# A gated quantized attention product and feed-forward layer: one context chunk centered on another engine, and two chunks of the second batch multiplied in turns

## The chip, the cores and the metric

One core of a Trainium2 chip runs the whole program. The metric is the device time of one execution in microseconds (us), lower is better; where several runs are named it is their median.

## What is computed

The reference, cut to what matters (B = 2 batches, 1024 rows of x, 2048 columns, a context of 2048 x 2048 per batch, all float32):

```
def fake_quant(x, scale, zp):
    q = jnp.clip(jnp.round(x / s + z), 0, 255)
    return (q - z) * s

x = x + tanh(g_xattn) * matmul(fake_quant(layernorm(x)), fake_quant(ctx))
y = layernorm(x)
y_ei = concat([y[..., :1638], -4 * y[..., 1638:]])
x = x + tanh(g_ffn) * scale * (y_ei @ kernel)        # kernel is 0 or 1
```

## The kernel before

**Staging.** x of one batch lies in X as 8 tiles of 128 rows. The first product works on whole numbers: a row tile is normalized (LN1), rounded to 0..255, centered (the zero point taken off) and turned, which gives A1T; the context is scaled to 0..255 into cq and centered into A2. A2 has two slots. Each holds one chunk, 512 columns of the context, as 8 granules of 2 x 128 context rows. Chunks are numbered C = 0 to 3 for the first batch and 4 to 7 for the second, granules g = 8C to 8C+7. Chunk C lies in slot C % 2, so it can be centered only when all groups of chunk C-2 are multiplied and its column sums are taken.

**First product.** `product1(b, c, m)` is a group: 16 matmuls of 128x512 (L921) that give one PSUM bank Y, for row tile m and chunk c of batch b. Four banks go round: a group waits until the group four before it has been taken (`y_taken`, L917). `g1` gives a group its number. VectorE takes each bank into X (`take1`, L1225). The column sums of a chunk correct for the zero points: acc gathers the granules of a chunk (GpSimd for chunks 1 to 3 in `pool_sums`, L610; VectorE for 4 to 7 in `ctx_sum`, L1180), and `column_sums` (L938) sums it over partitions with two matmuls. VectorE scales the result (`scale_corr`, L1200) and adds it to X (`pre`, L1215). PE's order stands in `first_groups` for chunks 0 and 1 of the first batch, where both are interleaved; everything else goes chunk by chunk.

**Where granules are scaled and centered.** ScalarE scales all granules (`ctx_scale`, L701). Centering: VectorE (`centered`, L1165) for chunk 0 and chunk 2, GpSimd (`pool_center`, L590) for chunk 1, ScalarE (`ctx_center`, L706) for chunk 3 and later. The function `a2(n)` names the semaphore that counts the n-th centered granule, by the engine that does it.

**Second product.** It multiplies the LN2 tiles with the kernel matrix in 16-bit high and low parts. Pairs of tiles go through a seven-product scheme (`product_s`, L1027): its operands are made by VectorE and ScalarE, turned by the DMA into XT or A1T, and its packed weights come from eight steps of `pack_t` (L1369 to L1381) on VectorE, placed beside takes of the first product. In the first batch, four tiles go through the plain `product2` (L957). While product2 runs, chunks 4 and 5 are centered, and LN1 of the second batch's tiles 0 to 5 is done (its tiles are numbered 8 to 15). Tiles 14 and 15 come last: their rounding (`u_round`, L1131) stands among VectorE's takes of chunk 4, and their turned halves are waited for by PE at groups (0, 6) and (0, 7) of the second batch.

**Second batch, chunks 4 and 5.** VectorE's list is written out by hand: takes of chunk 4 by `groups(1, 0, ...)`, then scale_corr, then for each tile of chunk 5 pre, the sums and packing steps that `beside_packing` hangs on that tile, and the take. `beside_chunk(C)` gives tile 0 the zeroing of acc, tile 1 the sums of the first two granules of chunk C = 6, and tiles 2 to 7 one granule each. The two lines that tie chunk 6 to the groups of chunk 4:

```
def a2_free(C):
    if C >= 2:
        act.wait_ge(y_ready, a2_users_done(C - 2))
        act.wait_ge(*summed_up(C - 2))
```

Each engine works through its own list in order.

Of the kernel before, what the change touches and what calls it, by code (L numbers as in the profile page):

```python
# [6 lines left out]
def gated_quant_ffn_kernel(nc, x, ctx_in, scalars, kw, out):  # L7
# [23 lines left out]
    MT = S // P  # L31
    KT = K // P
    W = 512
    NC = D // W
    UK = W // P
    GK = 2
    NG = KT // GK
# [11 lines left out]
    PLAIN = 2 * EARLY  # L49
# [9 lines left out]
    with st:  # L59
# [6 lines left out]
        def sem(name):  # L66
            return st.enter_context(nc.semaphore(name))
# [91 lines left out]
        def pc(i):  # L159
            return par[:, i:i + 1]  # L160
# [19 lines left out]
        a2_first = sem("a2_first")  # L180
        a2_ready = sem("a2_ready")
# [13 lines left out]
        a2_pool = sem("a2_pool")  # L195
# [12 lines left out]
        y_ready = sem("y_ready")  # L208
# [23 lines left out]
                  6: [((12, q),) for q in range(NC)], 7: [((13, q),) for q in range(NC)]}  # L232
        first_groups = [(0, 0), (0, 1), (0, 2), (1, 2), (1, 0), (1, 1), (0, 3), (0, 4), (1, 3), (0, 5), (1, 4), (0, 6),
                        (0, 7), (1, 5), (1, 6), (1, 7)]
        PE_TURNS = 3
        flipped = corr[:, 2:4, :].rearrange("p c n -> p (c n)").bitcast(BF16).rearrange("p (t q) -> p t q", q=P)
        ident = a1[:, 0, 0:P]

        def g1(b, c, m):

            if b == 0 and c < 2:
                return first_groups.index((c, m))
            return b * (2 * MT - PLAIN) * NC + c * MT + m

        def g2(b, m, q):

# [2 lines left out]
        def a2_users_done(C):  # L249

            b, c = divmod(C, NC)
            return g1(b, c, MT - 1) + 1
# [4 lines left out]

        def a2(n):

            if isinstance(n, int) and n <= 3 * NG:  # L260
                return (a2_pool, n - NG) if NG < n <= 2 * NG else (a2_first, n if n <= NG else n - NG)
            return (a2_ready, n - 3 * NG)

        def summed_up(C):

            if C == 0:
                return (corr_raw, 1)
            return (acc_pool, (NG - 1) * C) if C < NC else (acc_ready, NG * (C + 1 - NC))
# [92 lines left out]
        def _(sp):  # L361
# [21 lines left out]
            def turn_tile(L):  # L383

                sp.wait_ge(a1_ready, units(L) + 1)
                sp.dma_start_transpose(A1T[:, :, L, :], aw[L % 2]).then_inc(a1_turned[L % 2], 16)
# [18 lines left out]
            for name in ("x0 g0 g1 g2 g3 x1 g4 g5 g6 g7 x2 g8 g9 x3 g10 g11 x4 g12 g13 g14 g15 x5 x6 x7").split():  # L405
                (load_x if name[0] == "x" else load_ctx)(int(name[1:]))
            for L in range(PE_TURNS, MT):
                turn_tile(L)
# [270 lines left out]
        def _(act):  # L679
# [7 lines left out]
            def ctx_scale(g, s):  # L687

                if in_far(g):
                    act.wait_ge(far_arrived[g % ROUND - NEAR], 16 * (g // ROUND + 1))  # L690
                    src = staged(g)
                else:

                    act.wait_ge(ctx_arrived[s], 16 * (g // ROUND + 1) if isinstance(g, int) and g < 2 * ROUND
                                else (g - s) * 4 + (16 - 4 * 2 * FAR))
                    src = stage[:, s]
                ahead = 8 if isinstance(g, int) and g < 2 * ROUND else 4
                if not isinstance(g, int) or g >= ahead:

                    act.wait_ge(*a2(g - ahead + 1))  # L700
                nc.scalar.activation(cq(g, s), src, ACT.Relu, bias=pc(Z2), scale=pc(R2)).then_inc(c_scaled, 1)  # L701
# [13 lines left out]
            def scale(*gs):  # L715
                for g in gs:
                    ctx_scale(g, g % 4)
# [15 lines left out]
            def tile_center(L):  # L733

                act.wait_ge(u_rounded, L + 1)
                if L >= 2:

                    act.wait_ge(a1_turned[L % 2], a1_turns(L))
                    act.wait_ge(beta_ready, L - 1)
                nc.scalar.activation(aw[L % 2], xq[:, L % 2], ACT.Identity, bias=pc(N1),  # L740
                                     accum_out=rs1[:, L % 2, 0:1]).then_inc(a1_ready, 1)
# [67 lines left out]
            scale(12, 13, 14, 15)  # L809
            for L in range(3, MT):  # L810
                tile_center(L)
            scale(*range(16, 28))
            quantized(3)
            act.wait_ge(t_packed, 5)
            t_convert(0, "T2")
# [59 lines left out]
            n = EARLY * NOP  # L875
# [23 lines left out]
        def _(pe):  # L899
# [129 lines left out]
                last.then_inc(s_ready, 1)  # L1029

            for b in range(B):
                for c in range(2 if b == 0 else 0, NC):
                    for m in range(MT):
                        product1(b, c, m)
                        if m == 0 and b * NC + c > NC:
                            column_sums(b * NC + c)
                        if b == 0 and (c, m) in ((2, 3), (3, 0)):
                            column_sums(c)

                if b == 0:  # L1040
                    for i in range(EARLY):
                        for k in range(NOP):
                            for j in range(2):
                                product_s(i, k, j)
                    for m in range(PLAIN, MT):
                        for q in range(NC):
                            product2(m, q)
                            if m == 6 and q == 1:
                                column_sums(NC)
# [8 lines left out]
        def _(dve):  # L1058
            n = [0]
# [96 lines left out]
            def centered(*gs):  # L1156

                for g in gs:
                    C, j = divmod(g, NG)
                    if j == 0 and C == 2:  # L1160

                        dve.wait_ge(y_ready, a2_users_done(0))
                        dve.wait_ge(*summed_up(0))
                    dve.wait_ge(c_scaled, g + 1)
                    ts(A2[:, C % 2, j * GK:(j + 1) * GK, :], cq(g, g % 4), pc(N2), None, ALU.add)\  # L1165
                        .then_inc(a2_first, 1)
# [35 lines left out]
            def pre(b, c, m):  # L1202


                first, end = PRE_SPANS[b][c]
                dve.wait_ge(corr_ready, b * NC + end)
                dve.wait_ge(beta_ready, b * MT + m + 1)
                if b == 0 and c < NC - 1:
                    dve.wait_ge(y_taken, max(g1(b, i, m) for i in range(first, end)) + 1)
                elif first < c:  # L1210

                    dve.wait_ge(y_taken, g1(b, c - 1, m) + 1)
                xs = X[:, m, first * W:end * W]
                cs = corr[:, first:end, :].rearrange("p c n -> p (c n)")
                nc.vector.scalar_tensor_tensor(xs, xs, beta[:, m:m + 1], cs, ALU.add, ALU.add)\  # L1215
                    .then_inc(pre_ready, 1)

            def take1(b, c, m):

                y = g1(b, c, m)  # L1220
                if c in PRE_SPANS[b] and (b or c == NC - 1):
                    dve.wait_ge(pre_ready, b * PRES[0] + MT * sorted(PRE_SPANS[b]).index(c) + m + 1)
                dve.wait_ge(y_ready, y + 1)
                xs = X[:, m, c * W:(c + 1) * W]
                nc.vector.scalar_tensor_tensor(xs, Y[y % 4][:, :], pc(AL), xs, ALU.mult, ALU.add)\  # L1225
                    .then_inc(y_taken, 1)
# [26 lines left out]
            def groups(b, c, ms, beside=lambda m: None):  # L1253


                ms = list(ms)
                if c in PRE_SPANS[b]:
                    pre(b, c, ms[0])
                for m, after in zip(ms, ms[1:] + [None]):
                    beside(m)  # L1260
                    if after is not None and c in PRE_SPANS[b]:
                        pre(b, c, after)
                    take1(b, c, m)
# [21 lines left out]
            def first_takes(*places):  # L1285
                for i in places:
                    take1(0, *first_groups[i])
# [42 lines left out]
            betas(7)  # L1330
            first_takes(7)
            first_takes(8, 9, 10, 11, 12)
            centered(*range(2 * NG, 3 * NG))
            first_takes(13)
            scale_corr(0)
            scale_corr(1)

            def pres(c, *tiles):
                for m in tiles:
                    pre(0, c, m)  # L1340

            pres(1, 0)
            first_takes(14)
            pres(1, 1, 2)
            first_takes(15)
            pres(1, 3, 4)
            take1(0, 2, 0)
            pres(1, 5, 6)
            take1(0, 2, 1)
            pres(1, 7)  # L1350
            take1(0, 2, 2)
            take1(0, 2, 3)

            def pack_t(i, step):

# [250 lines left out]
            for q in range(NC):  # L1606
                u_round(2 * MT - 1, q, 1, MT - 1)
            row_beta(2 * MT - 1, MT - 1, 1)
            groups(1, 0, range(3, MT))
            scale_corr(NC)  # L1610
            scale_corr(NC + 1)

            def beside_packing(C, steps):
                sums = beside_chunk(C)

                def beside(m):
                    sums(m)
                    if m in steps:
                        pack_t(1, steps[m])
                return beside  # L1620

            groups(1, 1, range(MT), beside_packing(6, {1: 0, 3: 1, 5: 2, 7: 3}))
            scale_corr(NC + 2)
            groups(1, 2, range(MT), beside_packing(7, {1: 4}))

# [20 lines left out]
            for i in range(EARLY + 1, ALL):  # L1646
                more, n, T = i < ALL - 1, (i + 1) * NOP, tile_of(i, 0)
# [55 lines left out]
```

## Time and profile before

| | |
|---|---|
| median of 3 runs | 670.61 us |
| the three runs | 670.61, 669.28, 672.05 us |
| the profiled execution, its own time | 669.4 us |
| its span, first to last instruction | 667.7 us |
| granted TensorE clock, mean | 0.997 |
| busy: TensorE matmul | 643.8 us (96%) |
| busy: VectorE, ScalarE, GpSimd | 483.8, 284.7, 188.4 us |

Times inside the execution are counted from the span's start. PE is TensorE, DVE VectorE, ACT ScalarE, POOL GpSimd, SP the queue that issues DMAs.

### The profile page before, as it was taken

Reading aid. Unit: us, or ns where it says so; the run is one execution under the profiler, and the core shown is the slowest. Engines: PE = TensorE matmul, PEld = TensorE weight load, DVE = VectorE, ACT = ScalarE, POOL = GpSimd, SP = SyncE. Lnnn points to the kernel's source line nnn. Section 1 sums busy time; section 2 is a strip of 40 time slices with the busy share of each in tenths; the row PEclk is TensorE's granted clock in tenths of the full one; section 3 lists DMA queues with packets and bytes.
Section 4 is the critical chain, followed back from the end, with each engine's and each line's share of the span. In section 5 each row is a group of like instructions: output and inputs, shape, how many; then the busy total and the mean of one; then the engine's idle time right before and its main releaser. Section 6 shows DMA issues by size and latency. Waiting matters only on the chain. (4 is left out here: it accounts for less than half of the span.)

```text
span 667.7 us, 8431 instructions
## 1 busy us (share of the span) xinstructions
PE 643.8 (96%) x3078; PEld 295.3 (44%) x3078; DVE 483.8 (72%) x726; ACT 284.7 (43%) x293; POOL 188.4 (28%) x251
## 2 busy tenths in 40 slices
PE   3979989999999999999999999999999999999997
PEld 3534434444444444444444444444444444444443
DVE  4996499997987986577625569959888998655131
ACT  4765464184923145547645183646661311111000
POOL 1377586422324340111101000002241624123121
PEclk9989999999999999999999999999999999999999
DMA  8999972035177979798996364001556677736103
GB/s 304 401 340 254 280 245 97 1 60 98 32 140 191 274 204 266 193 217 198 310 208 157 59 233 127 1 1 31 98 95 124 159 170 121 184 63 169 53 0 127
DMA packets 156634, 104.90 MB, mean 157 GB/s; under 512 B 133808, under 2 KB 133808, under 8 KB 152624
## 3 DMA queue, kind: packets, MB, share of 16 engines
q1 hardware_dynamic: 156448, 104.35, 60.9%
q8 instruction: 25, 0.41, 0.3%
q14 instruction: 17, 0.14, 0.1%
q10 hardware_dynamic: 144, 0.00, 0.0%
HBM read 54.53 MB, written 16.78 MB: 107 GB/s over the span
## 5 line engine op out<-in xcount | busy, mean ns | idle before, releaser
L921 PE MATMUL Y<-A,A1T 128*128 128x512 bf16 x1024 | 225.6, 381 | 7.6 <-issue 2.9
L921 PEld LDWEIGHTS Y<-A,A1T 128*128 128x128 bf16 x1024 | 99.5, 98 | 131.5 <-issue 9.3
L957 PE MATMUL Y<-KW,XT 128*128 128x512 fp8e4 x512 | 111.0, 380 | 0.1
L620 POOL TENSOR_TENSOR X<-X,A 128x512 f32<-128x512 f32 x48 | 70.2, 1482 | 134.7 <-DVE A L1443 73.6
L1100 DVE BATCH_NORM_STATS2 bn<-X 128x6 f32<-128x512 f32 x128 | 78.9, 679 | 4.3 <-issue 4.1
L957 PEld LDWEIGHTS Y<-KW,XT 128*128 128x128 f16 x512 | 50.0, 98 | 60.8 <-issue 0.6
L1225 DVE SCALAR_TENSOR_TENSOR X<-Y,par,X 128x512 f32<-128x512 f32 x64 | 46.8, 745 | 18.4 <-PE Y L921 18.4
L701 ACT ACTIVATE cq<-stage,par 128x1024 uint8<-128x1024 f32 x44 | 52.6, 1228 | 17.6 <-DVE A L1165 11.0
L1027 PE MATMUL Y<-KW,XT 128*128 128x512 fp8e4 x256 | 56.1, 379 | 0.4 <-DMA XT<-hl 0.4
L576 POOL TENSOR_TENSOR w<-mv,par 128x1 f32<-128x1 f32 x16 | 5.0, 310 | 169.1 <-DVE mv L1104 169.1
L706 ACT ACTIVATE A<-cq,par 128x1024 bf16<-128x1024 uint8 x40 | 43.9, 1139 | 17.8 <-PE Y L921 17.2
L751 ACT ACTIVATE a<-uq,par 128x512 bf16<-128x512 uint8 x32 | 22.9, 716 | 64.9 <-DVE uq L1131 41.9
L1215 DVE SCALAR_TENSOR_TENSOR X<-X,beta,corr 128x512 f32<-128x512 f32 (+1 forms) x48 | 43.4, 916 | 0.7
L610 POOL TENSOR_TENSOR acc<-acc,A 128x1024 f16<-128x1024 f16 x18 | 43.0, 2389 | 2.6
L1027 PE MATMUL corr<-KW,XT 128*128 128x512 fp8e4 x192 | 42.1, 379 | 0.0
L1437 DVE SCALAR_TENSOR_TENSOR X<-corr,par,X 128x512 f32<-128x512 f32 x30 | 21.1, 741 | 26.5 <-PE corr L1027 26.3
L561 POOL TENSOR_TENSOR w<-mv,par 128x1 f32<-128x1 f32 x16 | 3.6, 222 | 124.9 <-DVE mv L1104 124.8
L1027 PEld LDWEIGHTS Y<-KW,XT 128*128 128x128 f16 x256 | 24.9, 98 | 30.9 <-DVE X L1225 0.9
L1027 PE MATMUL Y<-KW,A1T 128*128 128x512 fp8e4 x160 | 35.4, 380 | 0.0
L1437 DVE SCALAR_TENSOR_TENSOR X<-Y,par,X 128x512 f32<-128x512 f32 x30 | 21.4, 742 | 17.6 <-PE Y L1027 14.2
L1027 PEld LDWEIGHTS corr<-KW,XT 128*128 128x128 f16 x192 | 18.8, 98 | 22.6
L1027 PE MATMUL Y<-A1T 128*128 128x512 fp8e4 x128 | 28.3, 380 | 0.0
(128 smaller groups left out, 799.8 us busy)
## 6 DMA issues: line engine op xcount, KB each, us to landing
stage<-in_ctx SPq DMA_DIRECT2D x48, 512.0 KB, 6.0
X<-in_x SPq DMA_DIRECT2D x16, 1024.0 KB, 7.8
out<-X SPq DMA_DIRECT2D x15, 1024.0 KB, 5.0
KW<-in_ctx SPq DMA_DIRECT2D x16, 512.0 KB, 9.3
KW<-in_L_ffn_kernel SPq DMA_DIRECT2D x2, 2048.0 KB, 10.4
A1T<-a SPq DMA_TRANSPOSE x32, 4.9
out<-X SPq DMA_DIRECT2D x1, 512.0 KB, 2.6
out<-X SPq DMA_DIRECT2D x2, 256.0 KB, 2.5
```

What stands on the lines that cost most here:

```text
L610: gt(acc[:, :, :], granule(0) if j == 1 else acc[:, :, :], granule(j), ALU.add).then_inc(acc_pool, 1)
L620: gt(xs, xs, u_temp[:, j], ALU.add).then_inc(s_added, 1)
L701: nc.scalar.activation(cq(g, s), src, ACT.Relu, bias=pc(Z2), scale=pc(R2)).then_inc(c_scaled, 1)
L706: nc.scalar.activation(A2[:, slot, bass.ds(j * GK, GK), :], cq(g, s), ACT.Identity, bias=pc(N2)).then_inc(a2_ready, 1)
L751: nc.scalar.activation(a1[:, q % 2], uq[:, q % 2], ACT.Identity, bias=pc(N1), accum_out=rs1[:, p, q:q + 1]).then_inc(a1_ready, 1)
L921: last = nc.tensor.matmul(Y[y % 4][:, :], A1T[:, t, m, :], A2[:, C % 2, t, :], start=(t == 0), stop=(t == KT - 1))
L957: last = nc.tensor.matmul(Y[q % 4][:, :], XT[:, m % 2, t // UK, h, t % UK, :], KW[:, t, q * W:(q + 1) * W], start=(t == 0 and h == 0), sto ...
L1027: last = nc.tensor.matmul(bank, moved[:, h, t], rhs[:, t, j * W:(j + 1) * W], start=(t == 0 and h == 0), stop=(t == HU - 1 and h == 1))
L1100: last = nc.vector.bn_stats(bn[:, k, q], src[:, q * W:(q + 1) * W])
L1215: nc.vector.scalar_tensor_tensor(xs, xs, beta[:, m:m + 1], cs, ALU.add, ALU.add)\
L1225: nc.vector.scalar_tensor_tensor(xs, Y[y % 4][:, :], pc(AL), xs, ALU.mult, ALU.add)\
L1437: nc.vector.scalar_tensor_tensor(xs, bank_of(i, k, j), pc(AF), xs, ALU.mult, ALU.add)\
```

## The change

Centering of chunk 2 goes from VectorE to ScalarE, between the scaling of its last granule and the scaling of chunk 3's first; VectorE's corrections (`pres`) of tiles 0 to 7 are spread anew among its takes. In the second batch a new list `second_groups` sets the order of the 16 groups of chunks 4 and 5: six of chunk 4, two of chunk 5, and from there in turns, so that the groups of tiles 6 and 7 in chunk 4 come as the 9th and the 11th instead of the 7th and the 8th. VectorE's takes follow that order, and `column_sums(5)` follows (1, 0). Lines behind the change have higher numbers in the changed kernel (takes L1232, sums L1187, pre L1222, ctx_center L711).

```diff
+        second_groups = [(0, 0), (0, 1), (0, 2), (0, 3), (0, 4), (0, 5), (1, 0), (1, 1), (0, 6), (1, 2), (0, 7), (1, 3),
+                         (1, 4), (1, 5), (1, 6), (1, 7)]
...
-            return b * (2 * MT - PLAIN) * NC + c * MT + m
+            m += c * MT
+            if b == 1 and c < 2:
+                m = second_groups.index((c, m - c * MT))
+            return b * (2 * MT - PLAIN) * NC + m
...
-            if isinstance(n, int) and n <= 3 * NG:
-                return (a2_pool, n - NG) if NG < n <= 2 * NG else (a2_first, n if n <= NG else n - NG)
-            return (a2_ready, n - 3 * NG)
+            if isinstance(n, int) and n <= 2 * NG:
+                return (a2_pool, n - NG) if n > NG else (a2_first, n)
+            return (a2_ready, n - 2 * NG)
...
-            scale(*range(16, 28))
+            scale(*range(16, 24))
+            center(*range(16, 24))
+            scale(*range(24, 28))
...
             for b in range(B):
-                for c in range(2 if b == 0 else 0, NC):
+                for c, m in [] if b == 0 else second_groups:
+                    product1(b, c, m)
+                    if (c, m) == (1, 0):
+                        column_sums(NC + 1)
+                for c in range(2, NC):
                     for m in range(MT):
                         product1(b, c, m)
-                        if m == 0 and b * NC + c > NC:
+                        if m == 0 and b == 1:
                             column_sums(b * NC + c)
...
             first_takes(8, 9, 10, 11, 12)
-            centered(*range(2 * NG, 3 * NG))
-            first_takes(13)
             scale_corr(0)
             scale_corr(1)
...
-            pres(1, 0)
+            pres(1, 0, 1)
+            first_takes(13)
+            pres(1, 2, 3)
             first_takes(14)
-            pres(1, 1, 2)
+            pres(1, 4, 5)
             first_takes(15)
-            pres(1, 3, 4)
-            take1(0, 2, 0)
-            pres(1, 5, 6)
-            take1(0, 2, 1)
-            pres(1, 7)
-            take1(0, 2, 2)
-            take1(0, 2, 3)
+            pres(1, 6, 7)
+            for m in range(4):
+                take1(0, 2, m)
...
-            groups(1, 0, range(3, MT))
+            groups(1, 0, range(3, 6))
             scale_corr(NC)
             scale_corr(NC + 1)
...
-            groups(1, 1, range(MT), beside_packing(6, {1: 0, 3: 1, 5: 2, 7: 3}))
+            beside_second = beside_packing(6, {1: 0, 3: 1, 5: 2, 7: 3})
+            for c, m in second_groups[6:]:
+                if c:
+                    pre(1, 1, m)
+                    beside_second(m)
+                take1(1, c, m)
```

How the lists move, at the two places of which the prediction speaks. ScalarE in the first batch, from the scaling of chunk 2's last granule to the scaling of chunk 3's second half; before:

```order
L701 ACTIVATE XT<-KW,par 128x1024 [waits a2_pool,far_arrived7]
L701 ACTIVATE cq<-stage,par 128x1024 [waits a2_first,ctx_arrived0]
...
L706 ACTIVATE A2<-cq,par 128x1024 [waits c_scaled,acc_pool,y_ready]
L706 ACTIVATE A2<-cq,par 128x1024 [waits c_scaled] x3
L701 ACTIVATE cq<-stage,par 128x1024 [waits a2_ready,ctx_arrived0]
```

and in the changed kernel:

```order
L706 ACTIVATE XT<-KW,par 128x1024 [waits a2_pool,far_arrived7]
L711 ACTIVATE A2<-cq,par 128x1024 [waits c_scaled,corr_raw,y_ready]
L711 ACTIVATE A2<-cq,par 128x1024 [waits c_scaled] x3
L711 ACTIVATE A2<-XT,par 128x1024 [waits c_scaled] x4
L706 ACTIVATE cq<-stage,par 128x1024 [waits a2_ready,ctx_arrived0]
...
L711 ACTIVATE A2<-cq,par 128x1024 [waits c_scaled,acc_pool,y_ready]
L711 ACTIVATE A2<-cq,par 128x1024 [waits c_scaled] x3
L706 ACTIVATE cq<-stage,par 128x1024 [waits a2_ready,ctx_arrived0]
```

Eight centerings have come in ahead of the scaling of chunk 3; they were VectorE's.

VectorE in the second batch, from the take of group (0, 7) of chunk 4 to the take of group (1, 1) of chunk 5. The bank tells the group: groups numbered 0, 4, 8 go to Y0, 1, 5, 9 to Y1 and so on. Before ((0, 7) is Y3, (1, 0) Y0, (1, 1) Y1):

```order
L1225 SCALAR_TENSOR_TENSOR X<-Y3,par,X 128x512 [waits y_ready]
L1200 TENSOR_SCALAR corr<-corr,par 128x512 [waits corr_raw] x2
L1215 SCALAR_TENSOR_TENSOR X<-X,beta,corr 128x1024 [waits y_taken,beta_ready,corr_ready]
L1172 MEMSET acc 128x512 [waits corr_raw]
L1215 SCALAR_TENSOR_TENSOR X<-X,beta,corr 128x1024 [waits beta_ready,y_taken,corr_ready,acc_zeroed]
L1225 SCALAR_TENSOR_TENSOR X<-Y0,par,X 128x512 [waits y_ready,pre_ready]
L1180 TENSOR_TENSOR acc<-acc,A2 128x1024 [waits acc_ready,a2_ready] x2
L1369 TENSOR_SCALAR XT<-KW 128x4096 [waits t_packed]
L1215 SCALAR_TENSOR_TENSOR X<-X,beta,corr 128x1024 [waits y_taken,beta_ready,corr_ready]
L1225 SCALAR_TENSOR_TENSOR X<-Y1,par,X 128x512 [waits y_ready,pre_ready]
```

and in the changed kernel, from the take of (0, 5), the group numbered 5, on ((1, 0) is Y2, (1, 1) Y3, (0, 6) Y0, (1, 2) Y1, (0, 7) Y2):

```order
L1232 SCALAR_TENSOR_TENSOR X<-Y1,par,X 128x512 [waits y_ready]
L1207 TENSOR_SCALAR corr<-corr,par 128x512 [waits corr_raw] x2
L1222 SCALAR_TENSOR_TENSOR X<-X,beta,corr 128x1024 [waits y_taken,beta_ready,corr_ready]
L1179 MEMSET acc 128x512 [waits corr_raw]
L1232 SCALAR_TENSOR_TENSOR X<-Y2,par,X 128x512 [waits y_ready,pre_ready,acc_zeroed]
L1222 SCALAR_TENSOR_TENSOR X<-X,beta,corr 128x1024 [waits y_taken,beta_ready,corr_ready]
L1187 TENSOR_TENSOR acc<-acc,A2 128x1024 [waits acc_ready,a2_ready] x2
L1372 TENSOR_SCALAR XT<-KW 128x4096 [waits t_packed]
L1232 SCALAR_TENSOR_TENSOR X<-Y3,par,X 128x512 [waits y_ready,pre_ready]
L1232 SCALAR_TENSOR_TENSOR X<-Y0,par,X 128x512 [waits y_ready]
L1222 SCALAR_TENSOR_TENSOR X<-X,beta,corr 128x1024 [waits y_taken,beta_ready,corr_ready]
```

The two sums of chunk 6 stood four places behind the take of (0, 7). They now stand ahead of it, and ahead of the takes of (1, 1) and (0, 6) too.

## Rows read from the trace of the kernel before

**Rows 1.** The page: busy time, share of the span and instructions of each engine.
```profile
PE 643.8 (96%) x3078; PEld 295.3 (44%) x3078; DVE 483.8 (72%) x726; ACT 284.7 (43%) x293; POOL 188.4 (28%) x251
```

**Rows 2.** PE's waits: engine, line, released by, us, times, longest.
```profile
PE corr L967 <- ACT cq L701: 10.6, 1, 10.6
```

**Rows 3.** Timeline of PE, second batch: start, us, instruction, [idle before, released by].
```profile
356.78 24.34 PE L921 MATMUL Y<-A,A1T 128*128 128x512 bf16 x112
382.69 7.07 PE L921 MATMUL Y<-A,A1T 128*128 128x512 bf16 x32 [1.57 <-DMA A1T<-a]
...
390.03 27.79 PE L921 MATMUL Y<-A,A1T 128*128 128x512 bf16 x128
417.65 0.59 PE L938 MATMUL corr<-acc,ones 128*128 128x512 f16 x2
```

**Rows 4.** Timeline of PE, first batch, from 78 us.
```profile
78.27 12.04 PE L921 MATMUL Y<-A,A1T 128*128 128x512 bf16 x55
...
93.48 11.27 PE L921 MATMUL Y<-A,A1T 128*128 128x512 bf16 x50 [1.66 <-DVE A L1165]
104.58 0.59 PE L938 MATMUL corr<-acc,ones 128*128 128x512 f16 x2
105.02 17.43 PE L921 MATMUL Y<-A,A1T 128*128 128x512 bf16 x80
123.72 0.60 PE L938 MATMUL corr<-acc,ones 128*128 128x512 f16 x2 [1.28 <-POOL acc L610]
...
148.89 11.38 PE L1027 MATMUL Y<-KW,XT 128*128 128x512 fp8e4 x52 [0.39 <-DMA XT<-hl]
```

**Rows 5.** Timelines of DVE and ACT, first batch: centerings of chunks 2 and 3, last scaling.
```profile
83.22 10.20 DVE L1165 TENSOR_SCALAR A<-XT,par 128x1024 bf16<-128x1024 uint8 x4
77.57 1.24 ACT L701 ACTIVATE XT<-KW,par 128x1024 uint8<-128x1024 f32 x1 [3.81 <-DMA KW<-in_ctx]
94.66 4.25 ACT L706 ACTIVATE A<-cq,par 128x1024 bf16<-128x1024 uint8 x4
```

**Rows 6.** Timeline of POOL, first batch: the sums of chunk 3, in four windows.
```profile
105.26 2.13 POOL L610 TENSOR_TENSOR acc<-A 128x1024 f16<-128x1024 bf16 x1 [7.59 <-PE corr L938]
112.07 7.46 POOL L610 TENSOR_TENSOR acc<-acc,A 128x1024 f16<-128x1024 f16 x3
119.68 3.99 POOL L610 TENSOR_TENSOR acc<-acc,A 128x1024 f16<-128x1024 f16 x1
```

**Rows 7.** Timeline of DVE beside them: packing steps, take, pre, scale_corr.
```profile
115.22 2.33 DVE L1369 TENSOR_SCALAR stage<-KW 128x4096 uint16<-128x4096 uint16 x1
117.47 0.74 DVE L1225 SCALAR_TENSOR_TENSOR X<-Y,par,X 128x512 f32<-128x512 f32 x1
118.34 0.75 DVE L1215 SCALAR_TENSOR_TENSOR X<-X,beta,corr 128x512 f32<-128x512 f32 x1
119.01 2.67 DVE L1371 TENSOR_TENSOR XT<-stage,KW 128x4096 uint16<-128x4096 uint16 x1
...
125.74 0.75 DVE L1200 TENSOR_SCALAR corr<-corr,par 128x512 f32<-128x512 f32 x1
```

**Rows 8.** Timelines of ACT and DVE, second batch: centering and sums of chunk 6.
```profile
386.34 4.26 ACT L706 ACTIVATE A<-cq,par 128x1024 bf16<-128x1024 uint8 x4 [6.60 <-PE Y L921]
380.16 2.71 DVE L1225 SCALAR_TENSOR_TENSOR X<-Y,par,X 128x512 f32<-128x512 f32 x4
...
394.74 1.48 DVE L1180 TENSOR_TENSOR acc<-acc,A 128x1024 f16<-128x1024 f16 x2
396.13 1.22 DVE L1369 TENSOR_SCALAR XT<-KW 128x4096 uint16<-128x4096 uint16 x1
```

**Rows 9.** Windows of PE: start:end, us, busy (matmuls), granted clock, DMA share, GB/s.
```profile
36.99:39.20 2.21, 0.00 (x0) 1.00 1.10 424
39.20:42.50 3.30, 2.77 (x7) 0.50 1.01 419
91.81:93.48 1.67, 0.01 (x2) 1.00 0.59 205
```

More of the change, by code:

```diff
@@ L1159, in centered @@
                     C, j = divmod(g, NG)
-                    if j == 0 and C == 2:
-                        dve.wait_ge(y_ready, a2_users_done(0))
-                        dve.wait_ge(*summed_up(0))
                     dve.wait_ge(c_scaled, g + 1)
```

## The prediction

> **What bounds the kernel.** I read the page first: PE is busy for 643.8 of 667.7 us [rows 1], so the time is PE's work plus its waits. A change that removes no matmul can only add or remove waits of PE, or lower its clock. The waits view puts the longest, 10.6 us, at the start [rows 2]; the change does not touch it. I then read PE's timeline, where each gap shows with what ended it. The reader is to see four gaps in reach of the change: 1.66 us in the first group of chunk 2 and 1.28 us before chunk 3's column sums [rows 4], 0.39 us before the second product [rows 4], and 1.57 us in the second batch before tile 15's first group [rows 3]. Last come the timelines of the other engines around them, and the windows view for the clock.
>
> A matmul starts every (417.65 - 390.03) / 128 = 0.2158 us, so a group takes 3.45 us [rows 3]; column sums take 0.44 (105.02 - 104.58) [rows 4]. I count stalls from start to start, which is some 0.16 more than the printed idle time, since that is counted from the last matmul's end.
>
> **Part 1: chunk 2 centered on ScalarE.** Before, VectorE's last four centerings took 10.20 us, to 93.4 [rows 5], and PE waited for the last. ScalarE centers four granules in 4.25 us [rows 5]; it ends the last scaling of chunk 2 at 78.8 and would be done at 78.8 + 8 x 1.06 = 87.3. PE reaches chunk 2 at 78.27 + 48 x 0.2158 = 88.6, so it finds all granules. Its next column sums start at 78.27 + 112 x 0.2158 = 102.44 instead of 104.58 [rows 4]: **2.1 us gained**. The eight centerings cost ScalarE 8.5 us, hidden: its scaling of chunk 3, which had to follow VectorE's centerings one by one, now runs from 87.3 without stops and is centered by 105, while PE needs chunk 3 at 116.7. The loads that wait for this scaling on SP's queue, and the second half of the kernel matrix behind them, have that same slack. VectorE loses these centerings, over 10 us of work, so its takes come right behind PE's groups.
>
> **Part 2: chunk 3's column sums.** Here that gain is in danger. GpSimd adds seven granules, the first at 105.26, 0.68 behind the start of chunk 2's column sums, and PE waits for the seventh. An add is 2.13 us, one each 2.27. But the one from 119.68 took 3.99 [rows 6], and it ends 1.99 behind the end of VectorE's packing step at 121.68 (119.01 + 2.67) [rows 7]. The add from 116.61 ends at 119.54 (112.07 + 7.46 is the end of this third add [rows 6]), again 1.99 behind the end of a packing step, 115.22 + 2.33 = 117.55 [rows 7]. And a step ends 2.14 behind the add that it met (121.68 - 119.54). So they don't overlap: each waits for the other. The first step costs GpSimd 0.8, the next, of two inputs, 1.9.
>
> Now the new times. Adds start at 102.44 + 0.68 = 103.12, the fourth at 109.93 to 112.06. A take comes 0.2 behind its group. Group (2, 5) ends at 102.88 + 6.91 = 109.79; take, pre and the way to the packing step are 0.87 and 0.67 (117.47, 118.34, 119.01) [rows 7], so the first step is ready at 111.5, runs behind the fourth add, 112.06 to 113.14, and the fifth add ends at 115.13. Group (2, 6) ends at 113.24, so the second step is ready at 115.0, just ahead of that end: it goes first, to 117.27, and the sixth add ends at 119.26. The third step is ready at 117.2 + 1.54 = 118.7 and goes first too, to 121.40: a step that in the kernel before came only behind all adds. The seventh add ends at 123.39, and PE resumes at 123.44. It was ready at 102.88 + 80 x 0.2158 = 120.14. The stall grows from 1.44 (123.72 - 105.02 - 17.26) to 3.30: **1.9 us lost**. The bounds: without any packing step the adds end at 119.0 and the whole stall goes (a gain of 1.4 instead); all three steps in between is the most there can be. I take the three.
>
> **Part 3: the first operand.** PE resumes only 0.3 earlier, but VectorE's next `scale_corr` comes at 124.1 instead of 125.74 [rows 7], as its packing is done. The operand that PE waited for before the second product comes behind that list, so the wait of 0.55 (148.89 - 124.16 - 24.17) goes: **0.5 gained**.
>
> **Part 4: tile 15 asked for later.** PE stood from 356.78 + 24.17 = 380.95 to 382.69 [rows 3]. In the new order (1, 0) and its column sums, (1, 1), (0, 6) and (1, 2) are multiplied first, and (0, 7) starts at 391.75: **1.7 gained**. VectorE's take of (0, 3), which stands behind the tile's rounding, is done at 380.9 [rows 8], in time for the 8th group at 381.4.
>
> **Part 5: the new wait.** The first two sums of chunk 6 now stand ahead of the take of (1, 1), the group numbered 7. ScalarE may center chunk 6 only when chunk 4's last group, (0, 7), is done; that is now number 10. Number 11 needs the bank of number 7. So PE ends number 10 at 356.78 + 11 x 3.4525 + 0.44 = 395.20. ScalarE starts 0.2 later, as in the kernel before (386.34, behind the group's end at 386.14), and has two granules at 395.4 + 2.2 = 397.6 (four took 4.26) [rows 8]. VectorE adds the second, 0.7, runs the packing step, 1.14 (396.13 to the next row of its list), and the take, 0.75 (2.71 for four): 400.2. PE starts again at about 400.3. **5.1 us lost**. Nothing on VectorE can hide it: from the take of (0, 5) at 382.2 to that sum its list holds some 5 us of work, so it stands there from about 387.5 on. Behind it VectorE is late but ahead of PE's need: the take of (1, 3) comes after another 8.5 us of its list, at 408.7, and is needed at 414; the last sum of chunk 6 at 420.3, needed at 420.9.
>
> **Part 6: the clock.** What a new stall of 5 us does to the clock no row shows; the nearest are these. PE stood from 36.99 to 39.73, after sparse work. Its clock fell to 1.2 GHz (0.50 granted) at 39.2 and stayed for 3.3 us, in which only 7 matmuls started [rows 9]. Behind the stall of 1.67 us it stayed at 2.4 GHz (1.00) [rows 9]. The new stall is nearer to the first. Of 3.3 us at half speed half is lost if matmuls fill it: at most 1.7, at least 0 without a fall. I take **1.5 us lost**. The Trainium skill (TensorE: Matmul & The Clock Gate, What's actually happening) says that half speed is the state the array falls back to when idle, and that the moment of the switch shifts from run to run. By that rule the 5.1 us stall pays, and the 3.3 us one of part 2 may pay too; the rows leave the second open.
>
> **Sum.** -2.1 + 1.9 - 0.5 - 1.7 + 5.1 + 1.5 = +4.2 us. Against the profiled execution's 669.4 (span 667.7 and 1.7 around it) that is 673.6. This execution is at the low end: the median of the runs is 670.6, and the mean of all four times 670.3. I put the change on that mean: **674.5 us**.
>
> **Rivals.**
> - *A second fall of the clock*, in the 3.3 us stall of part 2. For it: it is longer than the idle 2.2 us after which the clock fell at 39.2. Against: PE was busy right up to it. +1.4 more: 675.9.
> - *The second packing step misses its turn.* It is ready 0.15 ahead of the fifth add's end and 0.3 ahead of the sixth's start. If it comes later, the sixth add goes first, and only one long step lies among the adds: they end 1.9 earlier, PE resumes at 121.6, and the 0.5 of part 3 is not gained. 4.2 - 1.4 = +2.8: 673.1. The Trainium skill (SBUF — State Buffer, Who interferes with whom) says that GpSimd and such a VectorE instruction hold a shared pair of ports whole, and that the one which issues first decides: by that rule the outcome hangs on these 0.3 us.
> - *No fall of the clock at all*: +2.7, 673.0. Against it stands the row at 39.2.
> - *Not slower: packing steps don't hold the adds up.* The place is the seven adds of chunk 3; from an end before 120.1 on PE doesn't stop there. The gain is 1.4 instead of a loss of 1.9, so +4.2 - 3.3 = +0.9, and 670.3 + 0.9 = 671.2, no change that can be told. It needs the long adds to have another cause than the steps beside them. Against: both end 1.99 behind a step's end. A real gain would need part 5 gone too, and the order of the list and the two waits leave no way out.
>
> **Chances.** Forecast 0.33, second fall 0.25, missed turn 0.22, no fall 0.11, not slower 0.09. A measurement of this kernel can tell about 0.5%, 3.35 us. The forecast lies 0.8 beyond that, so a fifth of it counts as no change; the second fall is slower; the missed turn and no fall are mostly within. Slower by over 0.5%: 0.27 + 0.25 + 0.06 + 0.02 = 0.60. Faster by over 0.5%: 0.03, out of the last case. Within: 0.37. The range runs from the upper half of the last case, 671.5, to the second fall with the clock's cost at its bound and some noise, 677.0.
>
> **What would show it.** In PE's timeline: no gap in chunk 2; a gap near 120 of 3.1 us printed, ended by GpSimd's acc, with the third packing step ahead of the seventh add; no gap at 381; a gap of about 5 us near 395 in front of the group numbered 11, (1, 3), ended by VectorE's sums or packing, and a stretch at 0.50 granted clock behind it. The prediction is wrong if the gap near 395 is under 4 us, if the clock holds there, or if PE passes chunk 3's column sums without a stop.

## The result

| | before | changed |
|---|---|---|
| median, 17 runs each | 671.03 us | 674.75 us |
| lowest to highest | 668.37 to 673.71 | 673.42 to 677.21 |
| profiled execution, its own time | 669.4 us | 675.18 us |
| its span | 667.7 us | 673.5 us |

The ratio is 1.0057, 95% interval 1.0043 to 1.0071: slower by 3.8 us, just beyond the 0.5% that the prediction set as its bound. The forecast was +4.2. The two profiled executions lie 5.8 us apart in span, more than the medians do; why is a point below.

PE's waits in the changed kernel, in the columns of [rows 2]:

```profile
PE Y L928 <- DVE X L1232: 4.9, 1, 4.9
PE corr L945 <- POOL acc L615: 3.1, 1, 3.1
PE Y L928 <- issue: 2.9, 1, 2.9
PE Y L964 <- DMA XT<-hl: 1.7, 1, 1.7
```

The waits for VectorE's centering and for tile 15's turned halves are gone. In their place are one of 4.9 us for a take, and one of 3.1 us where 1.3 stood. The last row, 1.7 us at the plain second product, is one that the prediction did not have. PE's timeline of the changed kernel, to be laid beside [rows 3, 4]:

```profile
77.98 12.25 PE L928 MATMUL Y<-A,A1T 128*128 128x512 bf16 x56
...
102.16 0.59 PE L945 MATMUL corr<-acc,ones 128*128 128x512 f16 x2
102.59 17.43 PE L928 MATMUL Y<-A,A1T 128*128 128x512 bf16 x80
123.15 0.61 PE L945 MATMUL corr<-acc,ones 128*128 128x512 f16 x2 [3.13 <-POOL acc L615]
...
147.76 12.46 PE L1034 MATMUL Y<-KW,XT 128*128 128x512 fp8e4 x57
...
301.56 13.97 PE L964 MATMUL Y<-KW,XT 128*128 128x512 fp8e4 x64 [1.69 <-DMA XT<-hl]
...
357.24 24.34 PE L928 MATMUL Y<-A,A1T 128*128 128x512 bf16 x112
381.41 0.59 PE L945 MATMUL corr<-acc,ones 128*128 128x512 f16 x2
381.84 13.98 PE L928 MATMUL Y<-A,A1T 128*128 128x512 bf16 x64
400.71 22.89 PE L928 MATMUL Y<-A,A1T 128*128 128x512 bf16 x96 [4.89 <-DVE X L1232]
423.44 0.59 PE L945 MATMUL corr<-acc,ones 128*128 128x512 f16 x2
```

The reader is to see distances, not times, since here the first of these rows starts 0.29 us earlier (77.98 against 78.27). From there to chunk 2's column sums it is 24.18 us, where it was 26.31. From those to chunk 3's it is 20.99, where it was 19.14. Group number 10 ends at 381.84 + 64 x 0.2158 = 395.65 and number 11 starts at 400.71: 5.06 us. From there, 96 matmuls should take 20.72 us at the spacing of 0.2158 us, and the next column sums come 22.73 us behind their start: 2.0 us went to the clock. The timelines of ScalarE and VectorE around that gap, and the window of the clock:

```profile
395.86 4.26 ACT L711 ACTIVATE A<-cq,par 128x1024 bf16<-128x1024 uint8 x4 [15.78 <-PE Y L928]
```

```profile
397.04 0.69 DVE L1187 TENSOR_TENSOR acc<-acc,A 128x1024 f16<-128x1024 f16 x1 [9.33 <-ACT A L711]
398.08 0.69 DVE L1187 TENSOR_TENSOR acc<-acc,A 128x1024 f16<-128x1024 f16 x1 [0.35 <-ACT A L711]
398.69 1.22 DVE L1372 TENSOR_SCALAR XT<-KW 128x4096 uint16<-128x4096 uint16 x1
399.82 1.40 DVE L1232 SCALAR_TENSOR_TENSOR X<-Y,par,X 128x512 f32<-128x512 f32 x2
```

```profile
395.80:397.40 1.60, 0.02 (x1) 1.00 0.00 0
397.40:404.20 6.80, 3.49 (x9) 0.54 0.24 65
```

The granted clock was still 1.00 at the start of the second window and 0.50 from about 398.0 to 404.8, 6.8 us, which gives the mean of 0.54. PE ran again from 400.71 on, so 4.1 us of its matmuls fell into the low stretch, and half of that is the 2.0 us.

VectorE stood 9.33 us at a sum whose granule ScalarE could not make before PE had finished group number 10. Behind it come the second sum, the packing step and the take, and only then PE. The circle runs PE, ScalarE, VectorE, PE, and its length is the stall.

The third packing step (DVE, L1376) and GpSimd's last add in the changed kernel:

```profile
118.44 2.68 DVE L1376 TENSOR_TENSOR stage<-XT,KW 128x4096 uint16<-128x4096 uint16 x1
```

```profile
119.11 3.98 POOL L615 TENSOR_TENSOR acc<-acc,A 128x1024 f16<-128x1024 f16 x1
```

The add ends at 123.09, 1.97 us behind the step's end at 121.12, as the two adds in [rows 6, 7] ended 1.99 behind theirs.

### The profile page after: what moved, and what is told of

Its sections match the earlier page's. It is cut to its first block, busy times and chain, and to the rows that moved or that the text cites. A ratio compares the mean times of both kernels' runs of the same rounds, so it can differ in the third digit from the quotient of the medians.

```text
span 673.5 us, 8430 instructions
## 1 busy us (share of the span) xinstructions
PE 645.3 (96%) x3078; PEld 296.6 (44%) x3078; DVE 469.3 (70%) x718; ACT 292.7 (43%) x301; POOL 188.5 (28%) x251
## 4 chain that ended last, share of the span: by engine, by line
PE 82%; DMA 6%; POOL 3%; DVE 3%; SPq 3%; issue 2%; ACT 1%; DVEq 0%; ACTq 0%; POOLq 0%
PE Y L928 30%; PE Y L1034 23%; PE corr L1034 21%; PE Y L964 8%; DMA A1T<-a 3%; POOL acc L615 3%; DMA KW<-in_ctx 2%; SPq L378 1%; DVE bn L1111 1%; SPq L368 1%; ACT a L756 1%; PE corr L945 0%; DMA XT<-hl 0%; ACT A L711 0%; DVE X L1440 0%
## 5 line engine op out<-in xcount | busy, mean ns | idle before, releaser
L1232 DVE SCALAR_TENSOR_TENSOR X<-Y,par,X 128x512 f32<-128x512 f32 x64 | 46.8, 745 | 25.7 <-PE Y L928 25.5
L711 ACT ACTIVATE A<-cq,par 128x1024 bf16<-128x1024 uint8 x44 | 48.1, 1139 | 23.2 <-PE Y L928 22.6
L1222 DVE SCALAR_TENSOR_TENSOR X<-X,beta,corr 128x512 f32<-128x512 f32 (+1 forms) x48 | 43.2, 915 | 0.7
L1187 DVE TENSOR_TENSOR acc<-acc,A 128x1024 f16<-128x1024 f16 x32 | 21.9, 683 | 9.9 <-ACT A L711 9.7
```

The source lines that it names most:

```text
L711: nc.scalar.activation(A2[:, slot, bass.ds(j * GK, GK), :], cq(g, s), ACT.Identity, bias=pc(N2)).then_inc(a2_ready, 1)
```

## The experiments

Two theories stood at the start. A: the sums of chunk 6 ahead of a take are the new wait in the second batch, and the shared path of VectorE and GpSimd is what eats the first batch's gain. B: the order of groups itself, or later limits, set the time. Each kernel ran 6 to 12 times beside the kernel before, and ratios are to that one. Each run's recorded expectation names its own theories by letters, and the verdict below it uses the letters of that expectation.

| run | median | ratio to before, interval |
|---|---|---|
| e1_center_only | 669.44 | 0.9960 (0.9943 to 0.9977) |
| e2_turns_only | 677.66 | 1.0078 (1.0052 to 1.0104) |
| e3_sums_later | 666.92 | 0.9938 (0.9915 to 0.9962) |
| e4_pack_later | 675.06 | 1.0058 (1.0038 to 1.0078) |
| e5_kept_busy | 673.67 | 1.0037 (1.0015 to 1.0059) |
| e6_stats_later | 674.54 | 1.0048 (1.0023 to 1.0073) |
| e7_all | 665.99 | 0.9918 (0.9884 to 0.9952) |
| e8_before_busy | 668.64 | 0.9964 (0.9943 to 0.9984) |
| e9_no_turns | 669.14 | 0.9969 (0.9949 to 0.9988) |
| e10_all_busy | 665.28 | 0.9912 (0.9889 to 0.9935) |

**The first batch's part alone** (e1_center_only): the kernel before with the edits of `a2`, of ScalarE's list, of `centered` and of the spread `pres`.

> Only the first batch's part: chunk 2 centered on ScalarE, corrections spread as in the change; the second batch as before. Theory A (what PE gains early is taken back before the second batch, because tile 6's turned halves for the plain second product arrive at a time that PE does not set): PE's timeline shows no gap in chunk 2 (-2.1), 3.3 us from start to start before chunk 3's column sums (+1.9), no wait for the first operand (-0.5), and 1.5 to 2 us at tile 6 of the second product (+1.6). Sum +0.8 or about 0 from before; the 1.6 us wait at 381 in the second batch is as before. Theory B (the wait for tile 6 is chance of one execution): no such gap, sum -0.8, 669.8 where before is 670.6.

The gaps are as both theories said: none in chunk 2, 3.13 us printed before chunk 3's sums.

```profile
77.95 24.34 PE L923 MATMUL Y<-A,A1T 128*128 128x512 bf16 x112
102.13 0.59 PE L940 MATMUL corr<-acc,ones 128*128 128x512 f16 x2
102.56 17.43 PE L923 MATMUL Y<-A,A1T 128*128 128x512 bf16 x80
123.12 0.60 PE L940 MATMUL corr<-acc,ones 128*128 128x512 f16 x2 [3.13 <-POOL acc L610]
```

The wait at tile 6 is 0.17 us here, so B holds for it. But the time is 0.4% below the kernel before, some 2.7 us, and neither theory had that.

**The second batch's part alone** (e2_turns_only): the changed kernel with the first batch put back.

> Only the second batch's part: chunks 4 and 5 in turns; the first batch as before. Theory A: the wait for tile 15 goes (-1.7), VectorE's sums of chunk 6 hold PE for 5.1 us before group (1, 3), and the clock falls behind it (+1.5 to +2.0): +4.9 to +5.4 us, ratio to before 1.007 to 1.008. Theory B (the turns cost little, the loss comes from both parts together): +1 or less. All gaps of the first batch as before.

The time is A's, 5.2 us above by the ratio. PE's timeline and the clock, though, show something at the first gap, where nothing had been changed:

```profile
93.78 12.95 PE L926 MATMUL Y<-A,A1T 128*128 128x512 bf16 x50 [1.67 <-DVE A L1174]
106.57 0.59 PE L943 MATMUL corr<-acc,ones 128*128 128x512 f16 x2
107.00 17.43 PE L926 MATMUL Y<-A,A1T 128*128 128x512 bf16 x80
127.56 0.60 PE L943 MATMUL corr<-acc,ones 128*128 128x512 f16 x2 [3.14 <-POOL acc L615]
```

```profile
92.10:93.78 1.68, 0.01 (x2) 1.00 0.53 179
95.66:98.60 2.94, 2.94 (x8) 0.50 0.74 202
```

Behind the same wait of 1.67 us that ended without harm in [rows 9], the clock fell to 1.2 GHz, 1.5 us after PE had gone on. The 50 matmuls took 12.79 us to the column sums instead of 11.10. VectorE thereby caught up, its third packing step came ahead of GpSimd's last add, and the wait for chunk 3's sums became 3.14 instead of 1.28. So one and the same piece of code costs 1.7 + 1.9 us more in one execution than in another. A new theory, D: the kernel before is often in the dear case, and the profiled one was in the cheap one.

**That gap filled in the kernel before** (e8_before_busy):

```diff
+                    if (b, c, m, t) == (0, 2, 0, KT - GK):
+                        for _ in range(28):
+                            nc.tensor.matmul(corr[:, 3, 0:P], ones[:, :], ones[:, :], start=True, stop=True)
                     if granular and t % GK == 0:
```

> The kernel before with 28 matmuls of 128x128 into a bank that nobody uses, ahead of the last granule of the first group of chunk 2, where PE waits 1.7 us for VectorE's centering (they add nothing to the output). Theory D (behind this wait the clock falls in some executions of the kernel before and not in others, which is why its times spread from 668.8 to 674.6 and why the profiled one, in which it held, stands at the low end): median 1 to 2 us below the kernel before, near 669.5, and a narrower spread. Theory E (the spread has nothing to do with that wait): no difference, or slightly slower, and the same spread.

D holds. With work that computes nothing the kernel is 0.36% faster (2.4 us), and its 12 times lie between 668.12 and 670.58, while those of the kernel before ran from 668.16 to 676.28.

The granted clock of every single execution is on record too, and it bears D out. Of 74 executions of the kernel before, run beside the experiments, the 16 with a mean granted clock of 0.999 or 1.000 took 669.1 us on average, and the 16 with 0.991 or 0.992 took 673.9. The profiled one had 0.997, and 43 of the 74 had less. Beside this run 8 of 30 executions of the kernel before had 0.992 or less; of the 12 with the gap filled none had. The windows in which PE waits, and the one behind:

```profile
90.00:93.50 3.50, 3.44 (x37) 1.00 0.55 182
93.50:97.00 3.50, 3.31 (x15) 1.00 0.68 208
```

**Sums of chunk 6 later** (e3_sums_later), in the changed kernel:

```diff
+                if C == 6:
+                    adds = {4: [g, g + 1], 5: [g + 2, g + 3], 6: [g + 4, g + 5], 7: [g + 6, g + 7]}
```

> The change with one edit: the eight sums of chunk 6 go beside tiles 4 to 7 of chunk 5, two each, instead of two at tile 1 and one at each later tile. Theory A (the sums ahead of the take of (1, 1) are the new wait): no gap near 395, no fall of the clock, 7 us less than the change: about 667.7, ratio to before 0.995. Theory B (the order of the groups itself, the banks or the late release of the slot, holds PE): the gap stays or moves to the first group of chunk 6, and the time is within 2 us of the change.

Theory A holds: by the two ratios the time is 8.0 us below the change's. Ten groups follow one another from the column sums of chunk 5 to those of chunk 6 without a gap, so in this profile the turns themselves cost nothing:

```profile
381.25 0.59 PE L945 MATMUL corr<-acc,ones 128*128 128x512 f16 x2
381.69 34.70 PE L928 MATMUL Y<-A,A1T 128*128 128x512 bf16 x160
416.22 0.59 PE L945 MATMUL corr<-acc,ones 128*128 128x512 f16 x2
```

**The new gap filled** (e5_kept_busy), in the changed kernel, ahead of group (1, 3):

```diff
+                    if (c, m) == (1, 3):
+                        for _ in range(80):
+                            nc.tensor.matmul(corr[:, 3, 0:P], ones[:, :], ones[:, :], start=True, stop=True)
```

> The change with 80 matmuls of 128x128 into a bank that nobody uses, put between group (0, 7) and group (1, 3), where PE otherwise stands still (they add nothing to the output). Theory A (the stall itself costs 5.1 us and the fall of the clock behind it 1.5 to 2.0 more): the granted clock stays at 1.00 around 395 to 405, group (1, 3) starts at the same time as in the change, and the time is 1.5 to 2 us less, about 673. Theory B (the clock's fall is hidden by VectorE's backlog, so it costs nothing): same time as the change.

PE's timeline and the window behind the gap:

```profile
380.61 13.98 PE L928 MATMUL Y<-A,A1T 128*128 128x512 bf16 x64
394.42 4.63 PE L1042 MATMUL corr<-ones 128*128 128x128 f16 x80
399.48 2.75 PE L928 MATMUL Y<-A,A1T 128*128 128x512 bf16 x12 [0.42 <-DVE X L1235]
```

```profile
399.50:406.00 6.50, 6.50 (x31) 1.00 0.64 207
```

The stall is the same, 5.06 us (399.48 - 380.61 - 13.81), and the clock holds, so the time of group (1, 3) does not hang on the clock but on VectorE's list. The ratio lies 0.2% under the change's, 1.3 us by the two ratios; their intervals overlap, so the medians alone don't show the gain. The best figure for the fall's cost is the 2.0 us of the timeline.

**Third packing step later** (e4_pack_later), in the changed kernel:

```diff
             pres(2, 7)
-            pack_t(0, 2)
             scale_corr(NC - 1)
+            pack_t(0, 2)
```

> The change with one edit: the third packing step goes behind scale_corr of chunk 3, so that it no longer stands among GpSimd's adds. Theory A (steps and adds exclude each other, and tile 6's turned halves come at their own time): the gap before chunk 3's column sums falls from 3.3 to about 1.4 us, the last add takes 2.1 us instead of 4; the gap at tile 6 grows by what PE gained, and the time stays within 0.5 us of the change, about 674.7. Theory B (no second limit behind it): 1.9 us less, 672.8. Theory C (the adds are slow for another reason): the gap stays 3.3.

The gap shrinks as A said: 1.26 us printed, from 3.13. PE's waits in this run:

```profile
PE corr L945 <- POOL acc L615: 1.3, 1, 1.3
PE Y L1034 <- DMA XT<-hl: 1.1, 1, 1.1
```

Yet the time is the change's, and not for A's reason: nothing waited at tile 6. Of the 1.9 us that PE gained it gave back more than half 26 us later, at the first turned operand of the second product. The moved step, 2.28 us long, now stands between `scale_corr` and the work on that operand, while in the changed kernel VectorE did it before `scale_corr` and then stood 2.67 us waiting for PE. The 0.6 us or so that are left the medians can't show.

**Statistics later** (e6_stats_later), in the changed kernel: in the plain second product `stats2(0, m + 2)` stands behind `lo(m + 1, q + 1)`.

> The change with one edit: in the plain second product VectorE's statistics of tile m + 2 go behind the low part of tile m + 1 instead of ahead of it. Theory A (the turned halves of tile 6 come late in most executions): no gap at tile 6, up to 1.6 us less than the change. Theory C (the gap at tile 6 was chance, as the run with the first batch's part alone shows 0.2 there): no difference that can be measured, 674.7.

C: no difference that the interval shows. Tile 6's wait over the profiles is 1.69 in the changed kernel, 2.17 in e9_no_turns, 0.2 in e1_center_only and e5_kept_busy, and 0.1 or nothing elsewhere. With one profile of each kernel no edit goes with it, and what makes it come stays open. This run's profile has the other chance event in full, the clock's fall behind the 3.1 us gap:

```profile
122.60:129.20 6.60, 5.64 (x14) 0.51 0.02 4
```

**All three edits** (e7_all), **without the turns** (e9_no_turns: e1_center_only with the packing step moved as above), and **with the early gap filled** (e10_all_busy: e7_all with `keep_warm(44)` behind `turn(2)`).

> The change with the three edits together: sums of chunk 6 later, third packing step behind scale_corr of chunk 3, statistics behind the low part. Expected from the single runs: as with the sums alone (666.9), less 0.6 (gap before chunk 3's sums 1.9 shorter, wait for the first operand 1.1), less up to 2 where the long gap before chunk 3's sums had let the clock fall: 665 to 666.3, ratio to before 0.991 to 0.992. If the gaps of the first batch are made up by later waits: 666.9.

> The first batch's part alone (chunk 2 centered on ScalarE) with the third packing step behind scale_corr of chunk 3, and the second batch as before: what the turns are worth once their wait is mended, against the run with all three edits. Theory: the wait for tile 15 (1.7 us start to start) is in it and the two edits of the second batch are not, so it lies 1.5 to 2.5 us above the run with all three edits: 667.5 to 668.5. If the turns were worth nothing: 666.

> The run with all three edits, and 44 matmuls of 128x128 behind the third turned tile, at 37 us, into the bank that the warm-up matmuls use, where PE stands for 2.9 us in every kernel of this case (they add nothing to the output). Theory: the clock, which fell at 39 to 41 us in nearly all profiles, holds, and the time is 1.0 to 1.7 us less than with the three edits: 664.3 to 665, below both kernels. Against it: VectorE sets the pace there, and the time saved on PE is waited for at the next take; then no difference.

e7_all is faster than both kernels, by 5.5 us than the one before. e9_no_turns lies 3.4 us above it by the ratios, more than the 1.7 of tile 15's wait: its profile also has 2.17 us at tile 6 and a fall of the clock behind that, so how much belongs to the turns is open beyond the 1.7. The window of e10_all_busy where PE otherwise stood:

```profile
36.00:39.70 3.70, 3.33 (x57) 1.00 1.08 414
39.70:46.00 6.30, 5.67 (x27) 1.00 1.17 392
```

The clock held, where it had fallen to 0.50 in [rows 9]. One profile would not show that the filling did it, since the clock also held there in the profile of e4_pack_later, with nothing filled. The single executions say more: all six of this kernel had a mean granted clock of 0.999 or 1.000, and the seven of e7_all had 0.995 to 0.999. New small waits took part of it back (1.5 us in three waits for GpSimd's centering instead of 0.5 in one in e7_all). The median is 0.7 us lower, but the ratios' intervals overlap almost wholly: not shown to be faster than e7_all.

## Why the prediction came out as it did, step by step

- **Part 1**, chunk 2's wait: 24.18 us against 26.31, 2.13 gained for 2.1 forecast. What the step missed is the clock. The wait was priced in the one profiled execution, where the clock held behind its 1.67 us, and part 6 took that row as the rule. In e2_turns_only it fell there, which also brought the longer wait for chunk 3's sums, and e8_before_busy gained 2.4 us by filling that wait alone. So in the median the first batch's part is worth about 2.7 us (e1_center_only), not 0.7 as parts 1 to 3 add up to. That the missing 2.0 us are this dear case is argued, not measured by itself: the mean granted clock of e1_center_only is hardly higher than that of the kernel beside it, 0.9960 against 0.9956, so most of it would be the 1.9 us of waiting that the fall brings with it, and not the slow matmuls.
- **Part 2**, chunk 3's sums: PE was ready at 102.59 + 80 x 0.2158 = 119.85 and started at 123.15, 3.30 for 3.30 forecast. All three packing steps took their turn, and in every profile of a kernel with the step in its old place and the new centering the gap is 3.1. The rival of the missed turn fell. So did the one that packing steps don't hold the adds up: with the third step moved away the gap was 1.3 again.
- **Part 3**, the first operand: its wait of 0.5 is gone, PE came to the second product 24.61 us behind the sums instead of 25.17.
- **Not in the prediction**: 1.7 us at tile 6 of the second product, in this one execution. It explains 1.6 of the 5.8 us between the profiles, and hardly any of the medians.
- **Part 4**, tile 15: 1.7 gained, as forecast.
- **Part 5**, the new wait: 5.06 for 5.1. Moving the sums removed it whole, with the order of groups kept (e3_sums_later).
- **Part 6**, the clock behind it: 2.0 in the profile, above the bound of 1.7. The low stretch was 6.8 us there, of which 4.1 were filled with matmuls, and not 3.3, so the bound from a single row was too short.
- **The rival of a second fall**, in the 3.1 us gap: it occurs (e3_sums_later, e6_stats_later) and fails to occur (the changed kernel's profile, e1_center_only, e5_kept_busy). From chunk 3's column sums to the second product PE took 25.92 and 27.56 us where it fell, against 24.61 in the changed kernel's profile: it costs 1.3 or 2.9 us, where the prediction had 1.4. Of the changed kernel's 17 executions the profiled one had a mean granted clock of 0.992; six had 0.990 or less and took 675.4 to 677.2 us, so a further fall in about a third of them is likely, though no profile of them shows where.

That the sum, +4.2, came so near to 3.8 is in part luck. The first batch's part gained about 2.0 us more than forecast. The second batch's part cost 5.2 (e2_turns_only) where parts 4 to 6 have 4.9, so it makes up 0.3 of that, and the two parts measured apart add up to +2.5. The 1.3 us from there to +3.8 lie within the intervals of the three ratios; the second falls above may be part of it, but that is not shown.

## What to carry to other kernels

A list written out by hand ties waits of different engines together: when groups are renumbered, look at every other instruction that waits for the old last one, and at what is queued behind it. Here two sums that stood harmlessly behind a take came to stand ahead of it, and closed a circle of 5 us; the fix was one table. And before a wait is priced from a trace, look whether all executions agree: a spread of several us between executions of the same kernel can be the clock falling behind a short wait in some of them, and then removing that wait is worth more than its row says. The mean granted clock of each execution, laid beside its time, tells it.

## What the runs showed of the hardware

- The clock of TensorE fell to 1.2 GHz behind a wait of only 1.67 us, in e2_turns_only, and held behind the same wait in the kernel before and behind 3.1 us in the changed kernel. The low stretch was 3.3 us long there, 6.6 behind the 3.1 us gap of e6_stats_later and 6.8 behind the 5.1 us stall of the changed kernel. The Trainium skill (TensorE: Matmul & The Clock Gate, What's actually happening) says that the moment of the switch shifts from run to run; the same code at both levels, here, agrees.
- With matmuls on a constant into an unused bank in waits of 1.7, 2.9 and 5.1 us the granted clock was 1.00 through and behind the wait in each of the three profiles. Filling the first of these waits made the kernel before 0.36% faster.
- VectorE's 16-bit steps of 128x4096 and GpSimd's adds took turns where they met: in both kernels an add, 2.13 us long by itself, ended 1.97 to 1.99 us behind the end of the step, whether the step had one input or two. The Trainium skill (SBUF — State Buffer, Who interferes with whom) says that the two engines share a pair of ports under an exclusive lock; the rows agree.
